# Orders of the first, the steady and the last batch in a float32 attention kernel with split operands

## The chip, the cores and the metric

One core of one Trainium2 chip runs the kernel. The metric is device time in microseconds (us) of one execution.

## The reference

For 32 images of 256 channels and 32x32 places (N = 1024) it computes

```python
qkv = jnp.einsum('oc,bchw->bohw', w_in, x) + b_in[None, :, None, None]
q, k, v = jnp.split(qkv, 3, axis=1)
scores = jnp.einsum('bchw,bcHW->bhwHW', q, k).reshape(b, h, w, h * w) / math.sqrt(c)
attn = jax.nn.softmax(scores, axis=-1).reshape(b, h, w, h, w)
h = jnp.einsum('bhwHW,bcHW->bchw', attn, v)
out = jnp.einsum('oc,bchw->bohw', w_out, h) + b_out[None, :, None, None] + x
```

## The kernel before, in words

Weights are folded ahead, so that a batch (one image) needs four projections "g" (scores from x directly) and eight "v" (values with the output weights in them). Every operand of TensorE is kept as a rounded part "hi" and a rest "lo", and a product is three passes (lo·hi, hi·lo, hi·hi). ScalarE (ACT) rounds to hi, VectorE (DVE) subtracts for g and v (lo), GpSimd (POOL) subtracts for x and for the exponentials e. Queries go in two halves j of 512, keys in eight tiles kt of 128, exponentials in four chunks c of two key tiles.

TensorE (PE) of a batch b: scores of half 0 (8 products, line 674), values of half 1 of batch b-1 (line 738), scores of half 1, values of half 0, then the 12 projections of batch b+1 (line 674 again): tiles t0, t1 (g), t2 to t5 (v), t6, t7 (g), t8 to t11 (v). Scores and projections go through a ring of four PSUM banks. Projection t waits until projection t-4 has left its bank, which is when DVE has written its lo part (`proj_out`); the first scores wait in the same way. Batches 1 to 30 run in a loop; batch 0 and batch 31 are written out with `first` and `last`.

ACT takes scores out of the ring (L379), takes exponentials (E, L386), rounds them (R, `round_p`, L393) and rounds projections (P: L365 for g, L368 and L370 for v). Its order over the second half of a batch is the string `ACT_ORDER` (in batch 0 `ACT_ORDER_FIRST`); DVE's steps there are M (subtract the maximum, L533) and P (lo of a projection, L541, L545). All engines work through their queues in order. In half 0 of every batch `exponentials` runs E0 E1 R0 E2 R1 E3, and R2 and R3 follow among the scores of half 1.

POOL makes e's lo part chunk by chunk (`split_p`, L282), adds up the exponentials (`sum_chunk`, `sum_pair`, L289, L295), makes x's lo part of the next batch (`split_x`, L276) and adds the residual (`add_residual`, L301).

DVE makes a denominator from the sum `dsum` (128 rows x 512 queries): transpose in 32x32 blocks and reduce (`quad_sum`, L497, L499), move the other three quadrants' 16 columns to the first by three copies (L515), reduce into each quadrant by four reductions (`gather_sum`, L518), reciprocal (`invert`, L523), transpose back (`spread_rden`, L528), scale the output (`scale_output`, L554). In batch 31 the exponentials of half 1 are added up by DVE itself (`tail_sum_step`, L505, L509), and `finish_tail` scales each half of the channels, ob, out of the ring (L562) and adds the residual (L566); SP stores each part when its `o_tail` comes (L267). On PE `values_tail` (L710) does the last values, with channel blocks ob after each other in the last chunk alone.

```python
ACT_ORDER = "E0 E1 R0 E2 R1 E3 P0 R2 P1 P2 P3 P4 R3"
ACT_ORDER_FIRST = "P0 E0 P1 P2 E1 P3 R0 P4 P5 E2 P6 R1 P7 E3 P8 R2 P9 R3"
```

(What the strings don't name of P0 to P11 follows at their end.)

Of the kernel before, what the change touches and what calls it, by code (L numbers as in the profile page):

```python
# [31 lines left out]
def attention_program(nc, x, w_in, b_in, w_out, b_out, out):  # L32
# [35 lines left out]

    ACT_ORDER = "E0 E1 R0 E2 R1 E3 P0 R2 P1 P2 P3 P4 R3"
    DVE_ORDER = "M0 M1 M2 M3"

    ACT_ORDER_FIRST = "P0 E0 P1 P2 E1 P3 R0 P4 P5 E2 P6 R1 P7 E3 P8 R2 P9 R3"
    DVE_ORDER_FIRST = "M0 P0 M1 P1 P2 M2 P3 P4 P5 M3 P6 P7"

    assert CHUNKS == 4 and CB == 2 and PROJ >= 10
# [28 lines left out]
    with ExitStack() as ctx:  # L106
# [16 lines left out]
        ws = sb("ws", [P, CB])  # L123
        ident = sb("ident", [P, P])
        ones = sb("ones", [P, P])

        wout_t = sb("wout_t", [P, CB, C])
        at = {p: sb(f"at_{p}", [P, CB, C], F32R) for p in ("hi", "lo")}
# [76 lines left out]
        exp_done = sem("exp_done")  # L205
        e_hi = sem("e_hi")
        e_lo = sem("e_lo")
        pv_tail = sem("pv_tail")
        sum_tail = sem("sum_tail")
        o_tail = sem("o_tail")  # L210
# [17 lines left out]
        @block.sync  # L228
        def _(sp):
            def load_half(b, th):  # L230
                part = slice(th * QH, (th + 1) * QH)
                sp.dma_start(raw[:, :, part], x_v[b, :, :, part]).then_inc(x_loaded[th], 16)

            def load(b):

                sp.wait_ge(x_fb, CB * b)
                for th in range(HALVES):
                    load_half(b, th)

            def store(b, j):  # L240
                sp.wait_ge(o_ready, HALVES * b + j + 1)
                sp.dma_start(out_v[b, :, :, j * QH:(j + 1) * QH], o[j][:]).then_inc(out_stored[j], 16)

            sp.dma_start(win[:, 0:2 * CB, :].rearrange("p (n t) c -> p n t c", t=CB),
                         w_in_v[:, 0:2]).then_inc(qk_loaded, 16)
            load_half(0, 0)
            sp.dma_start(wout[:], w_out_v).then_inc(wout_loaded, 16)
            sp.dma_start(win[:, 2 * CB:, :].rearrange("p (n t) c -> p n t c", t=CB),
                         w_in_v[:, 2:]).then_inc(wv_loaded, 16)
            load_half(0, 1)  # L250
            sp.dma_start(bv_row[:], b_in[2 * C:3 * C].unsqueeze(0).broadcast_to([P, C])).then_inc(bv_loaded, 16)
            load(1)

            def batch(b):
                store(b - 1, 0)
                load(b + 1)
                store(b - 1, 1)

            with sp.Fori(0, B // 2 - 1) as i:
                batch(2 * i + 1)  # L260
                batch(2 * i + 2)
            for j in range(HALVES):
                store(B - 2, j)
            store(B - 1, 0)
            for ob in range(CB):
                sp.wait_ge(o_tail, ob + 1)
                sp.dma_start(out_v[B - 1, :, ob, QH:], o[1][:, ob, :]).then_inc(out_stored[1], 16)  # L267
            sp.wait_ge(out_stored[0], 16 * B)
            sp.wait_ge(out_stored[1], 16 * (B + 1))

        @block.gpsimd
        def _(pool):
# [6 lines left out]
            def split_p(h, j, c):  # L279
                part = slice(CHUNK * c, CHUNK * (c + 1))  # L280
                pool.wait_ge(e_hi, CHUNKS * h + c + 1)
                nc.gpsimd.tensor_tensor(e["lo"][:, part, :], s[j][:, part, :], e["hi"][:, part, :].bitcast(F32),  # L282
                                        ALU.subtract).then_inc(e_lo, 1)

            def sum_chunk(h, j, c):
# [28 lines left out]
            def batch(b, par, first=False, last=False):  # L314
                h = HALVES * b
                if not first:
                    add_residual(b - 1, 0, 1 - par)
                for c in range(CHUNKS):
                    split_p(h, 0, c)
                if not first:  # L320
                    add_residual(b - 1, 1, 1 - par)
                sum_chunk(h, 0, 1)
                if not last:
                    for th in range(HALVES):
                        split_x(b + 1, th)
                for c in range(2, CHUNKS):
                    sum_chunk(h, 0, c)
                sum_pair(h)

                for c in range(CHUNKS):  # L330
                    split_p(h + 1, 1, c)
                if not last:
                    for c in range(1, CHUNKS):
                        sum_chunk(h + 1, 1, c)
                    sum_pair(h + 1)
# [4 lines left out]
                batch(2 * i + 2, 0)  # L340
            batch(B - 1, 1, last=True)
            add_residual(B - 1, 0, 1)

        @block.scalar
        def _(act):
# [68 lines left out]
            def batch(b, par, first=False, last=False):  # L414
# [6 lines left out]
                    take_scores(b, 1, kt)  # L421
                if not first:
                    keep_residual(b, par)
                exponentials(h, 0)
                for kt in range(early, KT):
                    take_scores(b, 1, kt)
                    if kt < early + 2:
                        round_p(h, 0, CHUNKS - 2 + kt - early)
                if not last:
                    for th in range(HALVES):  # L430
                        round_x(b + 1, th)
# [20 lines left out]
        def _(dve):  # L452
# [35 lines left out]
                nc.vector.transpose(mb[:].rearrange("p (b j) -> p b j", b=QB),  # L488
                                    m[:].unsqueeze(2).broadcast_to([P, QB, SQ])).then_inc(mb_ready, 1)

            def quad_sum(h, tail=False):

                if tail:
                    dve.wait_ge(sum_tail, KT - 1)
                else:
                    dve.wait_ge(sum_step, SUMS * (h + 1))
                nc.vector.transpose(dsum_t[:], mx[:] if tail else dsum[:]).then_inc(dsum_turned, 1)  # L497
                dve.wait_ge(dsum_turned, h + 1)
                nc.vector.reduce_sum(quads[:, 0, :], dsum_t[:], AX.X).then_inc(qsum_ready, 1)  # L499

            def tail_sum_step(h, kt):

                dve.wait_ge(exp_done, CHUNKS * h + kt // CHUNK + 1)
                if kt == 1:
                    nc.vector.reduce_sum(mx[:], s[1][:, 0:2, :].rearrange("p k q -> p q k"),  # L505
                                         AX.X).then_inc(sum_tail, 1)
                else:
                    dve.wait_ge(sum_tail, kt - 1)
                    nc.vector.tensor_tensor(mx[:], mx[:], s[1][:, kt, :], ALU.add).then_inc(sum_tail, 1)  # L509

            def gather_sum(h):

# [17 lines left out]
            def subtract_max(h, j, c):  # L530
                dve.wait_ge(mb_ready, h + 1)
                part = s[j][:, CHUNK * c:CHUNK * (c + 1), :]
                nc.vector.tensor_tensor(part, part, mb[:].unsqueeze(1).broadcast_to([P, CHUNK, QH]),  # L533
                                        ALU.subtract).then_inc(sub_done, 1)

            def split_proj(b, par, t, tiles=PROJECTIONS):
                dve.wait_ge(proj_hi, PROJ * b + t + 1)
# [19 lines left out]
            def finish_tail(b, par, ob):  # L557
# [1 line left out]
                dve.wait_ge(pv_tail, ob + 1)  # L559
                dve.wait_ge(rb_ready, h + 1)  # L560
                dve.wait_ge(out_stored[1], 16 * b)
                nc.vector.tensor_tensor(o[1][:, ob, :], ring[ob][:], rb[:].rearrange("p b j -> p (b j)"),  # L562
                                        ALU.mult).then_inc(o_scaled, 1)
                dve.wait_ge(x_fb, CB * (b + 1))
                dve.wait_ge(o_scaled, CB * h + ob + 1)
                nc.vector.tensor_tensor(o[1][:, ob, :], o[1][:, ob, :], res[par][:, ob, QH:],  # L566
                                        ALU.add).then_inc(o_tail, 1)


            at_ps = mb[:].rearrange("p (t c) -> p t c", t=CB)  # L570
# [22 lines left out]
            for t in range(CB, PROJ):  # L593
# [6 lines left out]
                if t == CB + 1:  # L600
# [3 lines left out]
                    dve.wait_ge(bout_loaded, 16)  # L604
                    nc.vector.tensor_tensor(fb[:], ws[:], bout[:], ALU.add).then_inc(fb_ready, 1)

            def divide(b, j, steps, banks=pv):

                h = HALVES * b + j
# [17 lines left out]
            def batch(b, par, first=False, last=False):  # L627
# [6 lines left out]
                        divide(b - 1, 0, [SCALES + kt - 1])  # L634
                maximum_everywhere(h)
                for c in range(CHUNKS):
                    subtract_max(h, 0, c)
                if not first:
                    divide(b - 1, 1, range(DIVIDE))
# [3 lines left out]
                if last:  # L643
                    for c in range(CHUNKS):
                        subtract_max(h + 1, 1, c)
                    divide(b, 0, range(DIVIDE))
                    for kt in range(1, KT):
                        tail_sum_step(h + 1, kt)
                    quad_sum(h + 1, tail=True)
                    gather_sum(h + 1)  # L650
                    invert(h + 1)
                    spread_rden(h + 1)
                    for ob in range(CB):
                        finish_tail(b, par, ob)
                else:
                    for kind, n in order(DVE_ORDER_FIRST if first else DVE_ORDER):
                        if kind == "M":
# [11 lines left out]
        def _(pe):  # L669
# [36 lines left out]
            def values_tail(b, par):  # L706
# [5 lines left out]
                                                stop=(kt == KT - 1 and i == len(PASSES) - 1))  # L712
                    return last

                for c in range(CHUNKS - 1):
                    pe.wait_ge(e_lo, CHUNKS * (HALVES * b + 1) + c + 1)
                    for kt in range(CHUNK * c, CHUNK * (c + 1)):
                        for ob in range(CB):
                            last = pair(kt, ob)
                    last.then_inc(pv_done, 1)  # L720
                pe.wait_ge(e_lo, CHUNKS * (HALVES * b + 2))
                for ob in range(CB):
                    for kt in range(KT - CHUNK, KT):
                        last = pair(kt, ob)
                    last.then_inc(pv_tail, 1)

            def values(b, j, par):

# [109 lines left out]
```

## Time and profile before

| | us |
|---|---|
| runs, median of 3 | 1782.98 (1782.9, 1782.98, 1785.48) |
| the profiled execution, its own time | 1783.11 |
| its span, first to last instruction | 1781.3 |
| PE busy in it | 1768.8 |
| granted clock of TensorE, mean | 0.998 |

Times in the rows are us from the start of the span. A row of the timeline gives the start, the length, the engine and line, the operation, what it writes and reads, how many instructions were merged, and in brackets the idle time ahead of it with what ended that. PEld is the weight load of TensorE. A row of the chain gives start, length and what ran.

### The profile page before, as it was taken

What the parts mean: (1) busy time and instruction counts of PE and PEld (TensorE: products, weight loads), DVE (VectorE), ACT (ScalarE), POOL (GpSimd) and SP (SyncE); (2) the same over time, 40 slices, a digit from 0 to 9 for tenths busy, and PEclk for the clock granted to TensorE, in tenths of its full rate; (3) what the DMA queues carried; (4) which work ended last, traced back from release to release, by engine and by line L of the source; (5) the groups of instructions that cost most, each with busy time, mean ns of one, the idle gap of its engine ahead of it and who ended that gap; (6) DMA issues with size and microseconds to landing.
All of it is one profiled execution on the core that took longest, in us unless ns stands there. A gap on an engine that the chain in (4) does not pass through costs nothing.

```text
span 1781.3 us, 27877 instructions
## 1 busy us (share of the span) xinstructions
PE 1768.8 (99%) x8506; PEld 1492.7 (84%) x8506; DVE 1382.3 (78%) x2582; ACT 1176.3 (66%) x1793; POOL 1439.9 (81%) x644
## 2 busy tenths in 40 slices
PE   9999999999999999999999999999999999999997
PEld 8788888888888888888888888888888888888886
DVE  5777877778777788777787777877778877778778
ACT  5676666676666666757667667666666666765764
POOL 1998777977779877789777797777987778877787
PEclk9999999999999999999999999999999999999999
DMA  2011111011110111010110101111011110011100
GB/s 74 11 38 48 47 35 47 12 47 47 47 36 24 35 47 47 35 37 21 47 47 35 47 12 47 47 36 46 13 46 47 47 35 28 31 47 47 35 24 36
DMA packets 36353, 68.51 MB, mean 38 GB/s; under 512 B 2800, under 2 KB 3184, under 8 KB 36336
## 3 DMA queue, kind: packets, MB, share of 16 engines
q1 hardware_dynamic: 35664, 68.30, 10.9%
q8 instruction: 9, 0.15, 0.0%
q10 hardware_dynamic: 672, 0.00, 0.0%
q14 instruction: 8, 0.07, 0.0%
HBM read 34.74 MB, written 33.55 MB: 38 GB/s over the span
## 4 chain that ended last, share of the span: by engine, by line
PE 96%; DVE 2%; POOL 1%; ACT 1%; issue 0%; DVEq 0%; POOLq 0%
PE ring L674 58%; PE pv L738 37%; POOL e_lo L282 1%; DVE s L533 0%; DVE mx L509 0%; PE pv L754 0%; ACT g_hi L365 0%; PE pv L747 0%; POOL x_lo L276 0%; POOL dsum L289 0%; ACT e_hi L393 0%; ACT s L386 0%; PE ring L779 0%; DVE m L482 0%; DVE den L518 0%
## 5 line engine op out<-in xcount | busy, mean ns | idle before, releaser
L282 POOL TENSOR_TENSOR e_lo<-s,e_hi 128x1024 fp32r<-128x1024 f32 x256 | 608.0, 2413 | 304.6 <-ACT e_hi L393 304.5
L379 ACT ACTIVATE s<-ring,sk 128x512 f32<-128x512 f32 x512 | 353.2, 691 | 260.1 <-PE ring L674 258.6
L386 ACT ACTIVATE s<-s 128x1024 f32<-128x1024 f32 x256 | 271.3, 1060 | 254.6 <-DVE s L533 250.3
L738 PE MATMUL pv<-e_hi,v_lo 128*128 128x512 f32 x1008 | 392.2, 389 | 1.4 <-POOL e_lo L282 1.4
L738 PE MATMUL pv<-e_hi,v_hi 128*128 128x512 f32 x1008 | 392.1, 389 | 0.0
L738 PE MATMUL pv<-e_lo,v_hi 128*128 128x512 f32 x1008 | 392.1, 389 | 0.0
L463 DVE TENSOR_TENSOR mx<-mx,s 128x512 f32<-128x512 f32 x384 | 267.9, 698 | 112.0 <-ACT s L379 106.3
L674 PE MATMUL ring<-x_hi,g_lo 128*128 128x512 f32 x1024 | 315.9, 390 | 0.0
L674 PE MATMUL ring<-x_lo,g_hi 128*128 128x512 f32 x1024 | 315.5, 389 | 0.0
L674 PE MATMUL ring<-x_hi,g_hi 128*128 128x512 f32 x1024 | 315.3, 389 | 0.0
L289 POOL TENSOR_TENSOR dsum<-dsum,s 128x1024 f32<-128x1024 f32 x126 | 304.1, 2413 | 13.6
L533 DVE TENSOR_TENSOR s<-s,mb 128x1024 f32<-128x1024 f32 x256 | 295.4, 1215 | 2.2
L393 ACT CAST e_hi<-s 128x1024 fp32r<-128x1024 f32 x256 | 266.9, 1043 | 0.1
L674 PEld LDWEIGHTS ring<-x_lo,g_hi 128*128 128x128 f32 x1024 | 192.2, 188 | 40.3
L674 PEld LDWEIGHTS ring<-x_hi,g_hi 128*128 128x128 f32 x1024 | 192.2, 188 | 40.0
L541 DVE SCALAR_TENSOR_TENSOR g_lo<-ring,gq,g_hi 128x512 fp32r<-128x512 f32 x128 | 96.0, 750 | 165.0 <-ACT g_hi L365 165.0
L738 PEld LDWEIGHTS pv<-e_hi,v_lo 128*128 128x128 f32 x1008 | 189.2, 188 | 41.2 <-POOL e_lo L282 1.8
L738 PEld LDWEIGHTS pv<-e_hi,v_hi 128*128 128x128 f32 x1008 | 189.2, 188 | 39.3
L738 PEld LDWEIGHTS pv<-e_lo,v_hi 128*128 128x128 f32 x1008 | 189.2, 188 | 39.1
L674 PEld LDWEIGHTS ring<-x_hi,g_lo 128*128 128x128 f32 x1024 | 190.1, 188 | 37.8 <-DVE v_lo L545 0.2
L276 POOL TENSOR_TENSOR x_lo<-raw,x_hi 128x1024 fp32r<-128x1024 f32 x64 | 152.8, 2412 | 7.2 <-ACT x_hi L351 7.2
L289 POOL TENSOR_TENSOR dsum<-s 128x1024 f32<-128x1024 f32 x63 | 152.1, 2414 | 0.0
(85 smaller groups left out, 2352.9 us busy)
## 6 DMA issues: line engine op xcount, KB each, us to landing
raw<-in_x SPq DMA_DIRECT2D x64, 512.0 KB, 4.5
out<-o SPq DMA_DIRECT2D x63, 512.0 KB, 2.8
win<-in_L_conv_w_in SPq DMA_DIRECT2D x1, 512.0 KB, 3.7
out<-o SPq DMA_DIRECT2D x2, 256.0 KB, 2.0
wout<-in_L_conv_w_out SPq DMA_DIRECT2D x1, 256.0 KB, 6.3
win<-in_L_conv_w_in SPq DMA_DIRECT2D x1, 256.0 KB, 6.5
bv_row<-in_L_conv_b_in SPq DMA_DIRECT2D x1, 128.0 KB, 7.0
bin<-in_L_conv_b_in ACTq DMA_DIRECT2D x1, 3.0 KB, 3.9
```

The source lines that it names most:

```text
L276: nc.gpsimd.tensor_tensor(xs["lo"][:, :, part], raw[:, :, part], xs["hi"][:, :, part].bitcast(F32), ALU.subtract).then_inc(x_lo, 1)
L282: nc.gpsimd.tensor_tensor(e["lo"][:, part, :], s[j][:, part, :], e["hi"][:, part, :].bitcast(F32), ALU.subtract).then_inc(e_lo, 1)
L289: nc.gpsimd.tensor_tensor(dsum2[:], a, s[j][:, CHUNK * c:CHUNK * (c + 1), :], ALU.add).then_inc(sum_step, 1)
L379: nc.scalar.activation(s[j][:, kt, :], ring[kt % RING][:], ACT.Identity, bias=sk[:, kt:kt + 1]).then_inc(scores_out, 1)
L386: nc.scalar.activation(s[j][:, part, :], s[j][:, part, :], ACT.Exp, scale=SCALE).then_inc(exp_done, 1)
L393: nc.scalar.copy(e["hi"][:, part, :], s[j][:, part, :]).then_inc(e_hi, 1)
L463: nc.vector.tensor_tensor(mx[:], mx[:], s[j][:, kt, :], ALU.max).then_inc(max_step, 1)
L533: nc.vector.tensor_tensor(part, part, mb[:].unsqueeze(1).broadcast_to([P, CHUNK, QH]), ALU.subtract).then_inc(sub_done, 1)
L541: nc.vector.scalar_tensor_tensor(out=g["lo"][:, i, part], in0=ring[t % RING][:], scalar=gq[:, i:i + 1], in1=g["hi"][:, i, part].bitcast(F3 ...
L674: last = nc.tensor.matmul(dst, stationary(a, cb), moving(m_, cb), start=(i == 0), stop=(i == len(steps) - 1))
L738: last = nc.tensor.matmul(pv[ob][:], v[par][a][:, kt, ob * P:(ob + 1) * P], e[m_][:, kt, :], start=(kt == 0 and i == 0), stop=(kt == KT - ...
```

## The change

The new order strings; `exponentials` of batch 0, half 0, replaced by E0 R0 E1 R1 E2 R2 E3 R3; the first chunk's lo part of that half made by DVE; POOL's three sums there put behind `split_x`; a constant `fold` (128x128: one where the two indices agree modulo 32), and in batch 31 a product with it in place of the copies and reductions of `gather_sum`; two single-tile subtractions on POOL for the first chunk of the last half; the last scaling of channel block 1 written to the PSUM bank `pv[1]`; the last residual of block 0 added by POOL.

```diff
-    ACT_ORDER = "E0 E1 R0 E2 R1 E3 P0 R2 P1 P2 P3 P4 R3"
+    ACT_ORDER = "E0 E1 R0 E2 R1 E3 P0 P1 P2 R2 P3 P4 P5 R3"
-    ACT_ORDER_FIRST = "P0 E0 P1 P2 E1 P3 R0 P4 P5 E2 P6 R1 P7 E3 P8 R2 P9 R3"
+    ACT_ORDER_FIRST = "P0 E0 P1 P2 E1 P3 R0 P4 P5 P6 P7 E2 P8 R1 P9 E3 P10 P11 R2 R3"
@@ SP, the last stores
-            for ob in range(CB):
-                sp.wait_ge(o_tail, ob + 1)
+            for ob, added in enumerate((first_added, o_tail)):
+                sp.wait_ge(added, 1)
@@ POOL, batch
+                if first:
+                    pool.wait_ge(e_lo, 1)
+                for c in range(1 if first else 0, CHUNKS):
                     split_p(h, 0, c)
                 if not first:
                     add_residual(b - 1, 1, 1 - par)
-                sum_chunk(h, 0, 1)
+                    sum_chunk(h, 0, 1)
                 if not last:
                     for th in range(HALVES):
                         split_x(b + 1, th)
+                if first:
+                    sum_chunk(h, 0, 1)
...
+                if last:
+                    for kt in range(CHUNK):
+                        split_p_tile(h + 1, 1, kt)
+                    for c in range(1, CHUNKS):
+                        split_p(h + 1, 1, c)
...
             add_residual(B - 1, 0, 1)
+            pool.wait_ge(o_scaled, CB * HALVES * B - 1)
+            nc.gpsimd.tensor_tensor(o[1][:, 0, :], o[1][:, 0, :], res[1][:, 0, QH:], ALU.add).then_inc(first_added, 1)
@@ ACT, batch
-                exponentials(h, 0)
+                if first:
+                    for c in range(CHUNKS):
+                        exp_chunk(h, 0, c)
+                        round_p(h, 0, c)
+                else:
+                    exponentials(h, 0)
@@ DVE
+            def tail_quads(h, total):
+                nc.vector.transpose(dsum_t[:], total).then_inc(dsum_turned, 1)
+                dve.wait_ge(dsum_turned, h + 1)
+                nc.vector.reduce_sum(qs[:], dsum_t[:], AX.X).then_inc(qsum_ready, 1)
+            def tail_invert(h, j):
+                dve.wait_ge(den_full, j + 1)
+                nc.vector.reciprocal(r[:], ring[2 + j][:, 0:QB]).then_inc(r_ready, 1)
+            def split_first(h, j):
+                part = slice(0, CHUNK)
+                dve.wait_ge(e_hi, 1)
+                nc.vector.tensor_tensor(e["lo"][:, part, :], s[j][:, part, :], e["hi"][:, part, :].bitcast(F32),
+                                        ALU.subtract).then_inc(e_lo, 1)
...
-                nc.vector.tensor_tensor(o[1][:, ob, :], ring[ob][:], rb[:].rearrange("p b j -> p (b j)"),
-                                        ALU.mult).then_inc(o_scaled, 1)
+                nc.vector.tensor_tensor(pv[1][:] if ob == 1 else o[1][:, 0, :], ring[ob][:],
+                                        rb[:].rearrange("p b j -> p (b j)"), ALU.mult).then_inc(o_scaled, 1)
+            def add_last(b, par):
                 dve.wait_ge(x_fb, CB * (b + 1))
-                dve.wait_ge(o_scaled, CB * h + ob + 1)
-                nc.vector.tensor_tensor(o[1][:, ob, :], o[1][:, ob, :], res[par][:, ob, QH:],
-                                        ALU.add).then_inc(o_tail, 1)
+                dve.wait_ge(o_scaled, CB * HALVES * B)
+                nc.vector.tensor_tensor(o[1][:, 1, :], pv[1][:], res[par][:, 1, QH:], ALU.add).then_inc(o_tail, 1)
...
+            nc.vector.reduce_sum(fold[:], ident[:].rearrange("p (a i) -> p i a", a=QUADS).unsqueeze(1).broadcast_to(
+                [P, QUADS, SQ, QUADS]), AX.X).then_inc(fold_ready, 1)
...
                 for c in range(CHUNKS):
+                    if first and c == CHUNKS - 1:
+                        split_first(h, 0)
                     subtract_max(h, 0, c)
...
-                    divide(b, 0, range(DIVIDE))
-                    for kt in range(1, KT):
+                    dve.wait_ge(sum_step, SUMS * (h + 1))
+                    tail_quads(h, dsum[:])
+                    for kt in range(1, CHUNK * 2):
                         tail_sum_step(h + 1, kt)
-                    quad_sum(h + 1, tail=True)
-                    gather_sum(h + 1)
-                    invert(h + 1)
+                    tail_invert(h, 0)
+                    divide(b, 0, range(3, DIVIDE))
+                    for kt in range(CHUNK * 2, KT):
+                        tail_sum_step(h + 1, kt)
+                    dve.wait_ge(sum_tail, KT - 1)
+                    tail_quads(h + 1, mx[:])
+                    tail_invert(h + 1, 1)
                     spread_rden(h + 1)
                     for ob in range(CB):
                         finish_tail(b, par, ob)
+                    add_last(b, par)
@@ PE, values_tail
+                def denominators(j):
+                    pe.wait_ge(qsum_ready, HALVES * b + j + 1)
+                    nc.tensor.matmul(ring[2 + j][:, 0:QB], fold[:].rearrange("p a i -> p (a i)"), qs[:],
+                                     start=True, stop=True).then_inc(den_full, 1)
+                for kt in range(KT - CHUNK):
+                    pe.wait_ge(e_lo, CHUNKS * (HALVES * b + 1) + (kt + 1 if kt < CHUNK else kt // CHUNK + 2))
+                    for ob in range(CB):
+                        last = pair(kt, ob)
+                    if kt % CHUNK == CHUNK - 1:
+                        last.then_inc(pv_done, 1)
+                    if kt == CHUNK - 1:
+                        denominators(0)
+                pe.wait_ge(e_lo, CHUNKS * (HALVES * b + 2) + 1)
                 for ob in range(CB):
                     for kt in range(KT - CHUNK, KT):
                         last = pair(kt, ob)
                     last.then_inc(pv_tail, 1)
+                    if ob == 0:
+                        denominators(1)
```

## Rows read from the trace of the kernel before

**Rows 1.** The page's first part: busy us (share) and instructions of each engine.

```profile
PE 1768.8 (99%) x8506; PEld 1492.7 (84%) x8506; DVE 1382.3 (78%) x2582; ACT 1176.3 (66%) x1793; POOL 1439.9 (81%) x644
```

**Rows 2.** The chain that ended last, in order of time: start, length, what ran.

```profile
6.56 1.23 PE mx L747 x12
...
81.30 10.88 PE pv L738 x48
...
882.64 22.29 PE ring L674 x120
```

**Rows 3.** Timeline of PE in batch 0.

```profile
43.74 0.61 PE L674 MATMUL ring<-x_hi,g_hi 128*128 128x512 f32 x2
45.72 0.50 PE L738 MATMUL pv<-e_hi,v_lo 128*128 128x512 f32 x1 [1.36 <-POOL e_lo L282]
...
57.54 0.73 PE L674 MATMUL ring<-x_hi,at_lo 128*128 128x512 f32 x2 [0.62 <-POOL x_lo L276]
...
70.07 0.73 PE L674 MATMUL ring<-x_hi,g_lo 128*128 128x512 f32 x2
```

**Rows 4.** Timelines of ACT, DVE and POOL in batch 0.

```profile
40.09 2.20 ACT L386 ACTIVATE s<-s 128x1024 f32<-128x1024 f32 x2 [0.44 <-DVE s L533]
...
50.15 2.01 ACT L351 CAST x_hi<-raw 128x1024 fp32r<-128x1024 f32 x2
...
38.83 4.61 DVE L533 TENSOR_TENSOR s<-s,mb 128x1024 f32<-128x1024 f32 x4
...
43.29 9.49 POOL L282 TENSOR_TENSOR e_lo<-s,e_hi 128x1024 fp32r<-128x1024 f32 x4 [29.70 <-ACT e_hi L393]
```

**Rows 5.** Timelines of PEld, ACT, DVE and POOL at the projections of a steady batch.

```profile
886.99 0.31 PEld L674 LDWEIGHTS ring<-wv_hi,x_hi 128*128 128x128 f32 x2
887.38 0.30 PEld L674 LDWEIGHTS ring<-wv_hi,x_lo 128*128 128x128 f32 x2
887.61 0.31 PEld L674 LDWEIGHTS ring<-wv_lo,x_hi 128*128 128x128 f32 x2
...
884.91 1.05 ACT L393 CAST e_hi<-s 128x1024 fp32r<-128x1024 f32 x1
885.85 0.69 ACT L365 ACTIVATE g_hi<-ring,gq 128x512 fp32r<-128x512 f32 x1
...
886.58 0.75 DVE L541 SCALAR_TENSOR_TENSOR g_lo<-ring,gq,g_hi 128x512 fp32r<-128x512 f32 x1 [0.77 <-ACT g_hi L365]
...
885.12 9.52 POOL L282 TENSOR_TENSOR e_lo<-s,e_hi 128x1024 fp32r<-128x1024 f32 x4
```

**Rows 6.** Timeline of DVE at the end of batch 31.

```profile
1761.66 0.60 DVE L515 COPY mb<-mb 32x16 f32<-32x16 f32 x3
...
1763.27 0.25 DVE L523 RECIPROCAL r<-den 128x16 f32<-128x16 f32 x1
...
1766.94 4.72 DVE L509 TENSOR_TENSOR mx<-mx,s 128x512 f32<-128x512 f32 x6
...
1775.88 0.69 DVE L562 TENSOR_TENSOR o<-ring,rb 128x512 f32<-128x512 f32 x1
1776.68 0.69 DVE L566 TENSOR_TENSOR o<-o,res 128x512 f32<-128x512 f32 x1
1777.29 0.68 DVE L562 TENSOR_TENSOR o<-ring,rb 128x512 f32<-128x512 f32 x1
1778.08 0.69 DVE L566 TENSOR_TENSOR o<-o,res 128x512 f32<-128x512 f32 x1
```

**Rows 7.** Timelines of PE and SP there, and DMA issues by size (us to landing).

```profile
1761.69 0.47 PE L710 MATMUL ring<-e_hi,v_lo 128*128 128x512 f32 x1 [0.51 <-POOL e_lo L282]
...
1777.40 1.74 SPq L267 DMA_DIRECT2D out<-o  x2
...
out<-o SPq DMA_DIRECT2D x63, 512.0 KB, 2.8
...
out<-o SPq DMA_DIRECT2D x2, 256.0 KB, 2.0
```

More of the change, by code:

```diff
@@ L125, in attention_program @@
         ones = sb("ones", [P, P])
+        fold = sb("fold", [P, QUADS, SQ])
+        qs = sb("qs", [P, QB])
         wout_t = sb("wout_t", [P, CB, C])
@@ L207, in attention_program @@
         e_lo = sem("e_lo")
+        fold_ready = sem("fold_ready")
+        den_full = sem("den_full")
+        first_added = sem("first_added")
         pv_tail = sem("pv_tail")
@@ L282, in split_p, with split_p_tile @@
                 nc.gpsimd.tensor_tensor(e["lo"][:, part, :], s[j][:, part, :], e["hi"][:, part, :].bitcast(F32),
+                                        ALU.subtract).then_inc(e_lo, 1)
+            def split_p_tile(h, j, kt):
+                pool.wait_ge(e_hi, CHUNKS * h + 1)
+                nc.gpsimd.tensor_tensor(e["lo"][:, kt, :], s[j][:, kt, :], e["hi"][:, kt, :].bitcast(F32),
                                         ALU.subtract).then_inc(e_lo, 1)
@@ L317, in batch @@
                     add_residual(b - 1, 0, 1 - par)
-                for c in range(CHUNKS):
+                if first:
+                    pool.wait_ge(e_lo, 1)
+                for c in range(1 if first else 0, CHUNKS):
                     split_p(h, 0, c)
@@ L328, in batch @@
                 sum_pair(h)
-                for c in range(CHUNKS):
-                    split_p(h + 1, 1, c)
-                if not last:
+                if last:
[5 more added lines that the diff above has]
+                    for c in range(CHUNKS):
+                        split_p(h + 1, 1, c)
                     for c in range(1, CHUNKS):
@@ L423, in batch @@
                     keep_residual(b, par)
-                exponentials(h, 0)
+                if first:
+                    for c in range(CHUNKS):
+                        exp_chunk(h, 0, c)
+                        round_p(h, 0, c)
+                else:
+                    exponentials(h, 0)
                 for kt in range(early, KT):
                     take_scores(b, 1, kt)
-                    if kt < early + 2:
-                        round_p(h, 0, CHUNKS - 2 + kt - early)
+                    if not first and kt < 2:
+                        round_p(h, 0, CHUNKS - 2 + kt)
                 if not last:
@@ L489, in spread_max, with quad_sum @@
                                     m[:].unsqueeze(2).broadcast_to([P, QB, SQ])).then_inc(mb_ready, 1)
[L491 to L497, printed above, removed]
+            def quad_sum(h):
+                dve.wait_ge(sum_step, SUMS * (h + 1))
+                nc.vector.transpose(dsum_t[:], dsum[:]).then_inc(dsum_turned, 1)
                 dve.wait_ge(dsum_turned, h + 1)
@@ L534, in subtract_max @@
                                         ALU.subtract).then_inc(sub_done, 1)
+            def split_first(h, j):
+                part = slice(0, CHUNK)
+                dve.wait_ge(e_hi, 1)
+                nc.vector.tensor_tensor(e["lo"][:, part, :], s[j][:, part, :], e["hi"][:, part, :].bitcast(F32),
+                                        ALU.subtract).then_inc(e_lo, 1)
             def split_proj(b, par, t, tiles=PROJECTIONS):
@@ L605, in _ @@
                     nc.vector.tensor_tensor(fb[:], ws[:], bout[:], ALU.add).then_inc(fb_ready, 1)
+            dve.wait_ge(consts_ready, 3)
+            nc.vector.reduce_sum(fold[:], ident[:].rearrange("p (a i) -> p i a", a=QUADS).unsqueeze(1).broadcast_to(
+                [P, QUADS, SQ, QUADS]), AX.X).then_inc(fold_ready, 1)
             def divide(b, j, steps, banks=pv):
@@ L645, in batch @@
                         subtract_max(h + 1, 1, c)
-                    divide(b, 0, range(DIVIDE))
-                    for kt in range(1, KT):
+                    dve.wait_ge(sum_step, SUMS * (h + 1))
+                    tail_quads(h, dsum[:])
+                    for kt in range(1, CHUNK * 2):
                         tail_sum_step(h + 1, kt)
-                    quad_sum(h + 1, tail=True)
-                    gather_sum(h + 1)
-                    invert(h + 1)
+                    tail_invert(h, 0)
[5 more added lines that the diff above has]
+                    tail_invert(h + 1, 1)
                     spread_rden(h + 1)
@@ L713, in pair @@
                     return last
[L715 to L721, printed above, removed]
+                def denominators(j):
+                    pe.wait_ge(qsum_ready, HALVES * b + j + 1)
+                    nc.tensor.matmul(ring[2 + j][:, 0:QB], fold[:].rearrange("p a i -> p (a i)"), qs[:],
+                                     start=True, stop=True).then_inc(den_full, 1)
+                pe.wait_ge(fold_ready, 1)
+                for kt in range(KT - CHUNK):
[7 more added lines that the diff above has]
+                pe.wait_ge(e_lo, CHUNKS * (HALVES * b + 2) + 1)
                 for ob in range(CB):
```

## The prediction

> **What bounds the kernel now.** I read the busy line first: PE is busy 99% of the span, every other engine 66 to 84% [rows 1]. So only what PE loses counts, and what lies before its first and behind its last product. The list of PE's waits holds few, all in batches 0 and 31, so I went to the chain, to find the pieces that repeat, and to the timelines. The reader should see three places.
>
> First, batch 0. PE issues its last scores at 43.74 (two products, so free at about 44.2) and starts the values at 45.72; the next projections start at 57.54, and the next scores at 70.07 [rows 3]. The values take 10.88 [rows 2], so 45.72 to 57.54 holds 0.94 that is no work, and 57.54 to 70.07 is 12.53 where a steady batch needs 22.29 - 10.88 = 11.41 [rows 2]. With 45.72 - 44.2 = 1.52 ahead of the values, PE loses 3.58 here.
>
> Second, each steady batch, where the busy line shows nothing, since records of pipelined products overlap. Loads of a v projection come every 0.24 in pairs, but the pair of t5 comes 0.39 after its forerunner (886.99 to 887.38, then 0.23 again) [rows 5]. t5 needs the bank of t1, whose lo part DVE writes from 886.58 to 887.33, having idled 0.77 for ACT; and ACT rounded t1 only at 885.85, behind R2 at 884.91 (1.05) [rows 5]. That is 0.15 a batch. By the whole stretch, 24 g products at 10.88/48 = 0.227 and 48 v products at 0.12 make 11.20 against 11.41, so at most 0.21.
>
> Third, the end. PE's last values start at 1761.69 [rows 7] and take another 10.88, so PE is done by about 1772.8; DVE goes on with denominators, products and sums until 1778.08 + 0.69 = 1778.77 [rows 6], and the last store ends the span 2.5 later.
>
> **The change, part by part.** *Batch 0, rounding at once.* The exponentials start at 40.09, about 1.05 each; a rounding is 1.05 too and waits for its exponential, some 0.05 [rows 4, 5]. So R0 ends at 42.25 instead of after E1. DVE's subtractions start at 38.83 and come every 1.15 (4.61 for four) [rows 4], so three are done by 42.3, and the lo part of chunk 0 runs next, 42.35 to 43.6. That operation, DVE on two SBUF inputs of 128x1024, has no row; I take the subtraction's 1.22 beside it as the nearest. Twice L566's 0.69 (two SBUF inputs, 128x512 [rows 6]) is 1.38, POOL's own 2.4 [rows 4] the far end: with that PE would wait until 44.8, a loss of 0.6; a faster one gains nothing, since PE is free only at 44.2. POOL's wait for it costs nothing: its next chunk needs R1, at 44.3. POOL's chunks 1 to 3 (2.37 apart) then end at 46.75, 49.1 and 51.5; PE, at 2.72 a chunk, wants them at 46.9, 49.6 and 52.3. The first is close, so up to 0.3 may be lost. Behind DVE's new step queue the last subtraction (for E3 at 46.3, ready 44.8) and the maxima of half 1, which wait for ACT anyway.
>
> ACT's work from 40.09 to 50.15 [rows 4] is the same, reordered, with four waits of 0.05 more; x's rounding starts at some 50.6, its first half is done at 51.65, and POOL, which puts its three sums and `sum_pair` (some 8.5) behind `split_x`, gives x's lo part at 54.1. PE ends the values at 44.2 + 10.88 = 55.1, so the 0.94 goes too. The late sums are due at `quad_sum` in batch 1, after 69, and end at 64.9. The projections start at 55.1 in place of 57.54. With six P's ahead of E2, ACT gives t4 to t7 without an exponential or R1 between them; t10 and t11 find their banks free, and I see only t5 wait some 0.2 for DVE, which does M1 first. So 11.2 + 0.2 brings the scores to 66.5 instead of 70.07: **3.5** gained (R2 and R3 come last, at 70.9, and PE wants their chunks only past 77).
>
> *ACT_ORDER.* P1 no longer stands behind R2. Counting back 2.16 (t2 to t4) from t5's load, t1 leaves PE at about 885.4; ACT rounds it by 886.1, DVE is done at 886.87, and t5 would load at 887.23. The stall goes. R2 and R3 come about 2.6 and 1.7 later, at 887.6 and 889.7; POOL's four chunks run from 885.12 at 2.37 [rows 5], so it wants R2 at 889.9 and R3 at 892.2: covered, by over 2. Next in danger is t7, whose bank needs P3's lo at 888.5 against 889.4. Of 0.15 to 0.21 I take 0.16; batches 1 to 30 do this: **4.8** (at best 6.3; 0 if another bank takes over).
>
> *The end.* Copies and reductions run 1761.66 to 1763.27, 1.61, twice [rows 6]. In their place stand a product on PE and the way there and back. No row has 16 columns; twelve one-column products of the same kind took 1.23 [rows 2], so two records cost at least 0.2, plus draining and two semaphores; I take 0.5, between 0.25 and 1.0. For half 0 that hides behind three of DVE's seven sums; for half 1 it lies bare. Saved: 1.61 + 1.11 = 2.72. The reciprocal reads PSUM now; 0.25 as before. PE starts the tail at 1761.0 instead of 1761.69, since POOL's half chunks (half of 2.4 [rows 4]) are there by then; it comes to the second product at 1770.8, and DVE's reduced sums are ready at 1771.5. PE waits 0.7 there, and behind it stand the last six products (1.36): done by 1773.4, 0.4 ahead of DVE's need.
>
> The last stage was product, sum, product, sum from 1775.88 to 1778.77, 2.89 [rows 6]; now product, product, sum. A step that takes the step before starts 0.80 after it (1775.88, 1776.68), one that doesn't 0.61 (1776.68, 1777.29) [rows 6]: 0.61 + 0.80 + 0.69 = 2.1, saved 0.79. The Trainium skill (VectorE: DVE Perf Modes, "The DRAIN you can't avoid") says that the next operation issues only when the pipeline is empty, semaphore or not; by that both steps would cost 0.80 and the sum come 0.2 later. The 0.61 speaks against it.
>
> DVE thus ends 3.5 earlier, at 1775.25. POOL's sum of block 0 (about 1.25) ends then too, so the two stores, 1.4 apart before, come together: SP needs some 0.4 for the first (two within 1.74, with the wait [rows 7]), and a store of twice the size takes 2.8 instead of 2.0 [rows 7], of which I charge 0.2. Tail: 3.5 - 0.6 = **2.9** (2.2 to 3.5). If POOL's sum is later than DVE's, the second store queues behind it on SP.
>
> At nothing stand the reduction for `fold`, 0.7 on DVE between batch 0's last lo part and its first maximum, where DVE idles 2.8 (0.7 of PE's start, if that cover were gone), and POOL's extra instruction in the tail (0.1, behind PE).
>
> **Sum.** 3.5 + 4.8 + 2.9 = 11.2. The profiled execution took 1783.11, 1.8 over its span and 0.13 over the median of 1782.98, so I forecast 1783.1 - 11.2 = **1771.9**.
>
> **Rivals.** *The stall only moves* (t7, or t5 behind DVE, waits as long): the steady 4.8 is lost, 1776.7. For it: four banks, four engines in order, margins under 1. Against: the times above, with 0.35 at t5. *The round trip becomes the bound at the end*: PE starts late or the product takes over 1.0, ob 1's six products behind it come after DVE needs them, and the tail gives 1.0: 1773.8. For it: PE waits there for DVE and DVE for PE. *Batch 0 gains only its first wait* because POOL's chunk 1 and t5 come late: 1.5 instead of 3.5, 1773.9. *Slower*: P3, now behind R2, leaves t3's bank late, and t7 waits in each of the 30 batches. It decides once P3's lo comes past 889.4, 0.9 later than I place it; slower by 0.2% needs (6.4 + 3.6)/30 = 0.33 of wait a batch, which is 1783.1 - 6.4 + 10 = 1786.7. Nothing in the rows delays ACT that much. *The change doesn't do what it says*, so that only the order strings act: 1783.1 - 4.8 - 1.0 = 1777.3.
>
> **How the numbers follow.** Forecast 0.71, moved stall 0.10, round trip 0.08, small gain in batch 0 0.05, strings alone 0.03, slower 0.03. The range runs from the best of each part (3.6 + 6.3 + 3.5 = 13.4, not all at once, so 13) to 1775.6, past the second and third rivals with half of the steady gain gone; moved stall, strings alone and slower, 0.16, lie outside: 1770.1 to 1775.6. About 0.2%, 3.6 us, is what a measurement here can tell from no change; all cases but the slower one and an unforeseen one end beyond it: faster 0.92, same 0.05, slower 0.03.
>
> **What would show it.** PE's values of batch 0 start at 44.2 without a wait, its next scores at 66.5; the chain's piece of 120 products falls from 22.29 to about 22.1; t5's loads come every 0.24; in batch 31 one PE wait for DVE of some 0.7, DVE's last sum ends 2.5 to 3 ahead of the end, and the two stores are issued within 0.5. Pieces still at 22.29, or a wait of PE in each batch, would prove the middle term wrong.

## The result, and the profile after

The changed kernel takes 1774.1 us in the median (1772.37 to 1774.18), the one before 1784.23 beside it: ratio 0.9944, interval 0.9932 to 0.9955, about 10 less. Its profiled execution took 1774.04 over a span of 1772.2.

The chain's pieces after the change (start, length, what ran), which answer to [rows 2]:

```profile
16.22 30.41 PE ring L726 x156
46.63 10.97 PE pv L800 x48
57.60 22.37 PE ring L726 x120
79.97 10.88 PE pv L800 x48
...
934.00 22.12 PE ring L726 x120
```

The repeating piece fell from between 22.25 and 22.29 to 22.12 in each of the 30 batches. In the steady batch's timelines (weight loads, ACT, DVE; t5's loads begin at 938.60) the pair of t5 now comes 0.24 after its forerunner, since P1 starts at 936.76, when PE is done with t1 and no rounding is ahead of it; DVE is through at 938.23:

```profile
938.36 0.31 PEld L726 LDWEIGHTS ring<-wv_hi,x_hi 128*128 128x128 f32 x2
938.60 0.31 PEld L726 LDWEIGHTS ring<-wv_hi,x_lo 128*128 128x128 f32 x2
...
936.76 0.69 ACT L386 ACTIVATE g_hi<-ring,gq 128x512 fp32r<-128x512 f32 x1 [0.39 <-PE ring L726]
...
937.48 0.75 DVE L580 SCALAR_TENSOR_TENSOR g_lo<-ring,gq,g_hi 128x512 fp32r<-128x512 f32 x1 [0.32 <-ACT g_hi L386]
```

Batch 0 in the timelines of PE, DVE and POOL. No row of PE here has a wait (the weight load of the values' second chunk waits 0.24 for POOL, which costs PE 0.09: the values take 10.97 instead of 10.88); the last scores are issued at 46.01, the projections begin at 57.44 and the next scores at 68.83, so 11.43 and 11.39 against 13.80 and 12.53 in [rows 3]:

```profile
46.01 0.62 PE L726 MATMUL ring<-x_hi,g_hi 128*128 128x512 f32 x2
57.44 0.62 PE L726 MATMUL ring<-x_hi,at_lo 128*128 128x512 f32 x2
68.83 0.63 PE L726 MATMUL ring<-x_hi,g_lo 128*128 128x512 f32 x2
...
44.53 1.22 DVE L572 TENSOR_TENSOR e_lo<-s,e_hi 128x1024 fp32r<-128x1024 f32 x1
...
46.70 7.13 POOL L287 TENSOR_TENSOR e_lo<-s,e_hi 128x1024 fp32r<-128x1024 f32 x3 [33.09 <-ACT e_hi L414]
53.97 4.77 POOL L281 TENSOR_TENSOR x_lo<-raw,x_hi 128x1024 fp32r<-128x1024 f32 x2
```

The end in the timelines of DVE, POOL, SP, PE and PEld, which answer to [rows 6, 7]:

```profile
1764.72 0.69 DVE L538 TENSOR_REDUCE qs<-dsum_t 128x16 f32<-128x512 f32 x1
1765.89 0.26 DVE L542 RECIPROCAL r<-ring 128x16 f32<-128x16 f32 x1 [0.49 <-PE ring L769]
1766.19 0.71 DVE L561 STREAM_TRANSPOSE rb<-r 128x512 f32<-128x512 f32 x1
1766.99 0.69 DVE L601 TENSOR_TENSOR o<-ring,rb 128x512 f32<-128x512 f32 x1
1767.60 0.69 DVE L601 TENSOR_TENSOR pv<-ring,rb 128x512 f32<-128x512 f32 x1
1768.39 0.69 DVE L607 TENSOR_TENSOR o<-pv,res 128x512 f32<-128x512 f32 x1
...
1767.76 1.26 POOL L363 TENSOR_TENSOR o<-o,res 128x512 f32<-128x512 f32 x1 [2.41 <-DVE o L601]
...
1769.05 0.82 SPq L272 DMA_DIRECT2D out<-o  x2
...
1765.46 0.40 PE L769 MATMUL ring<-qs,fold 128*128 128x16 f32 x2
...
1765.46 0.30 PEld L769 LDWEIGHTS ring<-qs,fold 128*128 128x128 f32 x2 [0.48 <-DVE qs L538]
```

DVE's last sum ends at 1769.08, 35.44 after the last scores of half 1 begin (1733.64 in the chain), before 39.35 after (1739.42); from there to the end of the span it is 3.12 instead of 2.5.

Three stretches of each trace take the comparison apart: from the chain's first projection of batch 0 (13.83 before, 16.22 after) to the first values of batch 1 [rows 2]; from there to the last scores of half 1 in batch 31; from there to the end.

| | batch 0 | steady | end |
|---|---|---|---|
| before | 67.47 | 1658.12 | 41.88 |
| changed | 63.75 | 1653.67 | 38.56 |
| gained | 3.72 | 4.45 | 3.32 |

That is 11.5, but the span fell by 9.1: the changed execution reached the first stretch 2.4 later. The granted clock of TensorE shows why (windows of before, then of the changed kernel: stretch, its length, busy us and instructions of PE, PEld, DVE, ACT and POOL, granted clock, DMA share, GB/s):

```profile
10.00:12.00 2.00, 2.00 (x10) 1.49 (x9) 0.00 (x0) 1.31 (x2) 1.62 (x2) 1.00 0.00 0
12.00:14.00 2.00, 2.00 (x11) 1.57 (x10) 1.46 (x3) 1.00 (x2) 1.60 (x1) 1.00 0.00 0
```

```profile
8.00:10.00 2.00, 2.00 (x18) 2.00 (x18) 1.01 (x4) 0.37 (x1) 1.55 (x1) 0.89 0.62 231
10.00:12.00 2.00, 2.00 (x7) 1.67 (x6) 0.69 (x1) 1.05 (x1) 1.58 (x2) 0.50 0.00 0
12.00:14.00 2.00, 2.00 (x8) 1.59 (x7) 0.00 (x0) 0.00 (x0) 1.61 (x1) 0.76 0.00 0
14.00:16.00 2.00, 2.00 (x12) 1.73 (x10) 1.07 (x2) 1.26 (x2) 0.00 (x0) 1.00 0.00 0
```

The clock fell to the lower of its two levels for some three microseconds. The executions of both kernels fall into two groups: those of before lie at 1782.6 to 1783.7 or 1785.0 to 1785.9, those of the changed kernel at 1772.0 to 1772.4 or 1774.0 to 1774.4. The changed kernel was traced once in each of its groups, with the fall (1774.04) and without it (1772.2, run 12); of before only the early group was traced, so that its late one has the same cause is likely and not shown. Like against like the change gains about 11.

### The profile page after: what moved, and what is told of

It reads as the page before. It is cut to its first block, busy times and chain, and to the rows that moved or that the text cites. A ratio compares the mean times of both kernels' runs of the same rounds, so it can differ in the third digit from the quotient of the medians.

```text
span 1772.2 us, 27873 instructions
## 1 busy us (share of the span) xinstructions
PE 1766.2 (100%) x8510; PEld 1493.5 (84%) x8510; DVE 1384.0 (78%) x2569; ACT 1176.0 (66%) x1793; POOL 1439.0 (81%) x645
## 4 chain that ended last, share of the span: by engine, by line
PE 98%; DVE 1%; issue 0%; ACT 0%; DVEq 0%; POOL 0%; POOLq 0%
PE ring L726 59%; PE pv L800 38%; DVE s L566 0%; PE pv L816 0%; DVE mx L532 0%; PE ring L841 0%; PE pv L809 0%; PE mb L809 0%; DVE rb L561 0%; DVE qs L538 0%; DVE dsum_t L536 0%; PE mx L809 0%; DVE mx L528 0%; PE ring L832 0%; PE ring L846 0%
```

## The experiments

Stretches are compared as above, since the fall of the clock at the start moves the totals by about 2; traces of the same code agree within 0.2 in the first stretch, 0.4 in the second and 0.1 in the last.

**1 to 3. Each part alone.** The kernel before with the new string; with the edits of batch 0; and with the end.

```diff
-    ACT_ORDER = "E0 E1 R0 E2 R1 E3 P0 R2 P1 P2 P3 P4 R3"
+    ACT_ORDER = "E0 E1 R0 E2 R1 E3 P0 P1 P2 R2 P3 P4 P5 R3"
```

> The kernel before with the new ACT_ORDER alone. Theory (the 30 stalls at t5 come from P1 standing behind R2): the chain's pieces of 120 products fall from 22.25 to 22.29 to 22.12, the stretch from the first scores of batch 1 to the last scores of half 1 in batch 31 is 4.5 shorter than 1669.35, the other stretches stay, and the median falls by 4.5. Rival (the stall went because batch 0 left the other engines further ahead, not because of the order): pieces stay at 22.25 or more and the time stays within 1 of before.

> The kernel before with the edits of batch 0 alone (its rounding at once, the first lo part on VectorE, the sums behind the split of x, the new ACT_ORDER_FIRST). Theory: from the last scores of batch 0 to the first scores of batch 1 the trace loses 3.5 (2.4 up to the projections, 1.1 within them), the pieces of 120 products stay at 22.25 to 22.29, and the median falls by 3.5. Rival (what batch 0 gains is given back by a wait in batch 1, since the chunks 2 and 3 of half 1 are rounded last): a wait of TensorE for the lo part of e appears in batch 1 and the gain is under 2.

> The changed kernel with the orders and batch 0 of the kernel before, so that the end of batch 31 alone is changed. Theory: from the last scores of half 1 to the end of the span 38.6 in place of 41.88, so 3.3 less, all else as before, and the median falls by 3.3. Rival (part of the end's gain comes from engines that were further ahead at its start): under 2.5.

| | batch 0 | steady | end | median |
|---|---|---|---|---|
| string alone | 67.37 | 1653.68 | 41.83 | 1778.96 |
| batch 0 alone | 63.84 | 1657.98 | 41.87 | 1779.8 |
| end alone | 67.33 | 1657.76 | 38.61 | 1779.83 |

Each moves its own stretch and no other, by what it moves in the whole, beside 1783.61 for before: ratios 0.9971 (0.9959 to 0.9984), 0.9979 (0.9969 to 0.9988) and 0.9976 (0.9966 to 0.9986). All three rivals fall, and by the stretches the parts add up: 3.6, 4.4 and 3.3 are 11.3 of the 11.5. The medians' gains (4.65, 3.81 and 3.78, 12.2 in all) add up less well, as they also hold how many executions of each fell into the later group. In the first and the second trace the chain's repeating piece is

```profile
883.37 22.12 PE ring L674 x120
```

```profile
934.01 22.27 PE ring L691 x120
```

**4 and 8. Where the rounding may stand.**

```diff
-    ACT_ORDER = "E0 E1 R0 E2 R1 E3 P0 P1 P2 R2 P3 P4 P5 R3"
+    ACT_ORDER = "E0 E1 R0 E2 R1 E3 P0 P1 R2 P2 P3 P4 R3"                # 4
+    ACT_ORDER = "E0 E1 R0 E2 R1 E3 P0 P1 P2 P3 P4 P5 P6 P7 R2 P8 R3"    # 8
```

> The changed kernel with R2 right behind P1 in ACT_ORDER (P0 P1 R2 P2 P3 P4 R3), so that two projections, not three, go ahead of it. Theory (P1 alone mattered): pieces of 120 products at 22.12 as in the changed kernel, and the same time within 0.5. Rival (P2 ahead of R2 is needed as well, since t6 waits for t2's bank): pieces at 22.2 or more, and a time 2 or more above the changed kernel's.

> The changed kernel with R2 behind P7 and R3 behind P8 in ACT_ORDER. Theory (GpSimd wants R2 only 2.3 after it now comes and has 8 to 10 idle in a batch, TensorE wants the chunks 10 later still): R2 ends some 2.9 past the point where GpSimd wants it, GpSimd waits there in each batch and catches up later, and the pieces stay at 22.12 to 22.2; the time stays within 1. Rival (a wait that moves): pieces of 22.4 or more, or a wait of TensorE for e's lo part, and the time rises by 0.3 or more a batch, 9 in all.

Steady stretches 1653.80 and 1654.06, medians 1772.38 and 1773.22. P1 ahead of R2 is enough, P2 need not be. In 8, POOL waits for R2 in every batch and PE hardly does: its pieces take 22.12 to 22.19 (chain, then POOL's timeline):

```profile
931.71 22.12 PE ring L726 x120
...
887.01 4.77 POOL L287 TENSOR_TENSOR e_lo<-s,e_hi 128x1024 fp32r<-128x1024 f32 x2 [2.72 <-ACT e_hi L414]
```

So the cover that the prediction named for the later R2 is there, and larger than it needed.

**6, 7 and 9. The parts of batch 0**, each taken back alone: DVE's first lo part given to POOL again (no `split_first`, POOL's loop from chunk 0), the old `ACT_ORDER_FIRST`, and POOL's first sum ahead of `split_x` (of the three sums only this one stood there before; the other two were behind it already). The diff is that of run 9:

```diff
-                    sum_chunk(h, 0, 1)
+                sum_chunk(h, 0, 1)
                 if not last:
                     for th in range(HALVES):
                         split_x(b + 1, th)
-                if first:
-                    sum_chunk(h, 0, 1)
```

> The changed kernel with the first lo part of batch 0 made by GpSimd again, as its first of four chunks, and not by VectorE. Theory: R0 ends some 1.1 earlier in any case, so GpSimd's chunk is there 0.5 to 0.6 after TensorE's last scores; the later chunks are each 2.4 behind the changed kernel, but TensorE needs 2.72 for each, so the wait is 0.5 at the values and x's lo part comes 2.4 later, which makes the projections wait 1.4 to 1.6: 1.5 to 2.1 lost in the stretch of batch 0. Rival (rounding at once alone brings it): under 0.5 lost.

> The changed kernel with the old ACT_ORDER_FIRST. Theory: the projections of batch 0 take 12.5 again instead of 11.4, so 1.1 lost, and nothing else. Rival (with the earlier start the old order would have done): within 0.3.

> The changed kernel with GpSimd's first sum of batch 0 ahead of the split of x again, as it was before. Theory: x's first lo part ends at 58.75 instead of 56.34 (in the times of the changed kernel's trace) while TensorE is free for the projections at 57.5, so it waits 1.2 to 1.4 there, and the stretch of batch 0 grows by that. Rival (the split of x was covered anyway): under 0.3.

The first stretch is 64.34, 64.94 and 65.03 instead of 63.75: 0.6, 1.2 and 1.3 lost. Run 7 came as the theory said (1.1), with one wait of PE of 0.56 for DVE's g_lo. In 9 the loss is the one expected (1.2 to 1.4), the wait for x's lo part is a little shorter, and the other 0.3 goes in the projections, whose 120 products take 22.63 instead of 22.37:

```profile
56.29 0.73 PE L724 MATMUL ring<-x_hi,at_lo 128*128 128x512 f32 x2 [0.95 <-POOL x_lo L281]
```

Run 6 is a miss. PE waits 0.42 for the first chunk, but not for x's lo part (PE, then POOL):

```profile
47.52 0.50 PE L796 MATMUL pv<-e_hi,v_lo 128*128 128x512 f32 x1 [0.42 <-POOL e_lo L287]
...
45.05 9.51 POOL L287 TENSOR_TENSOR e_lo<-s,e_hi 128x1024 fp32r<-128x1024 f32 x4 [31.52 <-ACT e_hi L412]
```

POOL, idle until then, starts its four chunks after R0 and ends them 0.3 later in the stretch than it ended three, which began after R1; the theory had counted a whole chunk of 2.4 more. What is left of the 3.7, some 0.6, I put down to the earlier R0 itself and to overlaps; no run takes the new rounding order back alone.

**5 and 10. The last stage.** In 5 the last product goes to SBUF again; in 10 ACT issues the last store (the second diff leaves out what goes from SP).

```diff
-                nc.vector.tensor_tensor(pv[1][:] if ob == 1 else o[1][:, 0, :], ring[ob][:],
+                nc.vector.tensor_tensor(o[1][:, ob, :], ring[ob][:],
...
-                nc.vector.tensor_tensor(o[1][:, 1, :], pv[1][:], res[par][:, 1, QH:], ALU.add).then_inc(o_tail, 1)
+                nc.vector.tensor_tensor(o[1][:, 1, :], o[1][:, 1, :], res[par][:, 1, QH:], ALU.add).then_inc(o_tail, 1)
```

```diff
+            act.wait_ge(o_tail, 1)
+            act.dma_start(out_v[B - 1, :, 1, QH:], o[1][:, 1, :]).then_inc(out_stored[1], 16)
```

> The changed kernel with the last product of channel block 1 written to SBUF instead of the PSUM bank, so that VectorE's last sum reads two SBUF operands while GpSimd adds block 0. Theory (the bank matters because the two engines share a way into SBUF): the last sum takes over 1.0 in place of 0.69, or GpSimd's 1.26 grows, and the end comes 0.3 to 1.3 later. Rival (it was of no account): 0.69 and 1.26 as before, the end within 0.1.

> The changed kernel with the very last store issued from ScalarE's queue and not as the second one of SyncE's. Theory (SyncE's issue of the first store holds the second up by 0.4): from the last scores to the end of the span 0.3 to 0.4 less than 38.56. Rival (the two stores share the DMA engines, and the second lands when both are through): within 0.1.

In 5 (DVE, POOL, SP) the last sum does take longer:

```profile
1766.19 1.19 DVE L607 TENSOR_TENSOR o<-o,res 128x512 f32<-128x512 f32 x1
...
1765.57 1.26 POOL L363 TENSOR_TENSOR o<-o,res 128x512 f32<-128x512 f32 x1 [2.44 <-DVE o L601]
...
1766.86 0.90 SPq L272 DMA_DIRECT2D out<-o  x2
```

DVE is done 35.93 after the last scores began (1731.45), 0.49 later, yet the end comes after 38.65: the unchanged code gives 38.56 to 38.63 (result, runs 3 and 12), so what is lost is 0.1 at most. In 10 the second store is issued 0.07 behind the first (SP, then ACT's queue; below them the issues with KB and us to landing), and the end comes after 38.55, as without it:

```profile
1769.04 0.35 SPq L271 DMA_DIRECT2D out<-o  x1
...
1769.11 0.37 ACTq L476 DMA_DIRECT2D out<-o  x1
...
out<-o SPq DMA_DIRECT2D x1, 256.0 KB, 2.2
out<-o ACTq DMA_DIRECT2D x1, 256.0 KB, 2.7
```

Both theories fall for the end. In all three traces the first store is issued 35.39 to 35.41 after the last scores began, and the end follows 3.1 to 3.2 later, whether the second is issued 0.1 or 0.5 behind. In 10 the second store lands 2.7 after its issue, where such a store took 2.0 before and one of twice the size 2.8 [rows 7]: the two behave like the one of twice the size. So neither SP's queue nor the PSUM bank sets the end (0.1 at most each). What remains is POOL's sum of block 0, ahead of the first store, and the transfer of both; this is by elimination, as no run moved that sum. The untraced executions of 10, 1771.7 to 1771.9, lie 0.1 to 0.7 below the early group of the changed kernel; their starts are not known, and in the traces the first projections of that group begin anywhere between 13.7 and 14.6, so that is no proof of a gain.

**11. POOL's half chunks** taken back for one of 2.4 (with PE's counts).

```diff
-                if last:
-                    for kt in range(CHUNK):
-                        split_p_tile(h + 1, 1, kt)
-                    for c in range(1, CHUNKS):
-                        split_p(h + 1, 1, c)
-                else:
-                    for c in range(CHUNKS):
-                        split_p(h + 1, 1, c)
+                for c in range(CHUNKS):
+                    split_p(h + 1, 1, c)
+                if not last:
```

> The changed kernel with GpSimd making the first chunk of the last half in one piece of 2.4 again. Theory: TensorE starts its last values 0.5 later; its first product with fold is then done some 0.3 after VectorE wants it, and the end comes 0.2 to 0.4 later. Rival (TensorE waits for VectorE at the second product anyway, so its start is covered): within 0.1.

The end stretch is 39.12, 0.56 more. The first of PE's last values waits for POOL, and DVE's first reciprocal waits for PE, which it did not in the changed kernel (PE, then DVE):

```profile
1756.35 0.47 PE L757 MATMUL ring<-e_hi,v_lo 128*128 128x512 f32 x1 [0.50 <-POOL e_lo L287]
...
1759.50 0.26 DVE L537 RECIPROCAL r<-ring 128x16 f32<-128x16 f32 x1 [0.44 <-PE ring L764]
```

The direction and the way are the theory's, the size (0.2 to 0.4) is exceeded: DVE's second reciprocal starts 32.79 after the last scores began, instead of 32.25, so the delay of the first product with `fold` passes on to the end whole. The prediction had this product hidden behind three sums; in the changed kernel it is, with nothing to spare.

**12. The changed kernel again.**

> The changed kernel once more, on the chip of the three before it. By the stretches of its first trace: 63.7 to 63.8 from the first projection of batch 0 to the first values of batch 1, 1653.7 from there to the last scores, 38.6 to the end; its executions fall into two groups 2 to 2.5 apart, as those of the kernel before do, by where TensorE's clock rises and falls in the first 14 us.

63.76, 1653.68 and 38.63, with an early start (14.33), no fall of the clock and a span of 1770.4. Its executions: 1772.04, 1772.2, 1774.21, 1774.42. No version was clearly better than the changed kernel.

## Why the prediction was right, and where its sizes were off

*Batch 0*, forecast 3.5: 3.5 to 3.7. PE's values follow the scores with no wait, their second chunk costs the 0.09 that the prediction had feared (up to 0.3), and the projections take 11.39 as summed (11.4). DVE's operation on two SBUF inputs took 1.22, the value taken; the parts are shown by 6, 7 and 9.

*The order string*, 4.8: 4.45, 0.148 in each of 30 batches. The cause is shown by 1 and 4. The term was a little too large: it took 0.16 a batch, 0.01 more than the gap of the loads. The stall did not move (rival one), and PE has no wait for t7 (the slower rival).

*The end*, 2.9: 3.3. The trip over PE took 0.48 (1765.41 to 1765.89) for the 0.5 assumed, and the last stage 2.09 for 2.1. What was mis-sized is DVE's chain up to the second transpose: the transpose to transpose distance fell from 11.51 to 9.56, 1.95 and not 1.61. Of the 0.34, some 0.13 is the first sum, which now starts 0.60 behind a reduction that it doesn't need, where the copies started 0.73 behind it; most of the rest is the reciprocal's place between two sums that had to wait for each other. The weight load for the second product with `fold` waited 0.48, where PE was to wait 0.7. That first 0.61 and then 0.79 separate the three last operations again speaks against the prediction's reading of the Trainium skill (VectorE: DVE Perf Modes, "The DRAIN you can't avoid"), by which both would be equal. The same section adds that a next operation that is not held starts earlier, and the 0.61 agrees with that. Of the 0.6 given back behind DVE (3.12 for 2.5, a little outside the 2.5 to 3 that was to show it) the size was right and the reason wrong: 0.4 of it was charged to SP's queue, and 10 shows that a second store issued 0.4 sooner gains nothing.

*The total*, 1771.9: 0.1 under the early group of the changed kernel's executions and 2.2 under their median. The sum of the parts, 11.2, is met (11.4 to 11.5 by the stretches), in part by luck, since the steady term was 0.35 too large and the other two 0.2 and 0.4 too small. The step that missed is the assumption that the profiled execution's start stands for the median: it was one of the early ones, and three of the four executions of the changed kernel are late ones. By time alone 1774.1 lies nearer to two rivals, the round trip (1773.8) and the small gain of batch 0 (1773.9); the stretches rule both out, with 3.3 instead of 1.0 at the end and 3.7 instead of 1.5 in batch 0.

## What to carry to other kernels

A busy share of 99 or 100% can hide a wait in each turn of a loop: compare the spacing of weight loads within a turn, and the length of the chain's repeating piece with the sum of its products. A 0.15 wait thirty times was worth more (4.4) than all that was gained at the end of the kernel (3.3). Before paying for a faster last operation, see what the last transfer waits for; half a microsecond on DVE was worth 0.1 at most here.

## What the runs showed of the hardware

A DVE operation with two SBUF inputs beside a running GpSimd operation took 1.19 where the same with one input in PSUM took 0.69 (run 5 and the changed kernel). With GpSimd idle two SBUF inputs cost nothing: in the kernel before the same sum took 0.69 at 1776.68 [rows 6], after GpSimd's last operation had ended at 1771.00, and twice the size took 1.22 in batch 0 of the changed kernel.

```profile
1768.57 2.43 POOL L301 TENSOR_TENSOR o<-o,res 128x1024 f32<-128x1024 f32 x1
```

The Trainium skill (GPSIMD Engine Reference, "Key points") states that the two engines share their way into SBUF and contend when DVE has two SBUF inputs; this trace agrees, and GpSimd's own 1.26 did not grow.

TensorE's granted clock is 1.00 at the start of every trace, but the first large products (four of 256 columns, eight records) took 1.73 to 2.74, where eight records of that size always took 1.73 a little later, as here in the chain of the changed kernel:

```profile
5.21 2.25 PE mb L809 x8
...
14.49 1.73 PE pv L809 x8
```

In the five of fourteen traces where the first ones took 2.23 or more the granted clock fell to 0.50, its lower level, at 9.5 to 10.6, within 0.5 of the end of twenty records of one-column products (1.23 + 0.89), and rose again some three microseconds later. The first projections then came at 16.2 to 16.7; in the nine traces with 2.16 or less the clock never fell, and they came at 13.7 to 14.6. What makes the first products differ was not settled.
